# Causal attention in batches: maxima and the last group's attention first, and shared-bank copies between a head's two exponentials

**Profile.** How to read it: one execution, slowest core, us unless ns; L and a number is a source line. 1 busy time by engine, 2 the same in 40 slices (tenths; PEclk the granted TensorE clock), 3 DMA queues, 4 the chain that set the end, 5 groups by cost and what they waited for, 6 DMA issues and landing times. The chain is left out here.

```text
span 4615.5 us, 70998 instructions
## 1 busy us (share of the span) xinstructions
PE 4002.0 (87%) x24296; PEld 2398.7 (52%) x24408; DVE 3213.3 (70%) x4707; ACT 2255.0 (49%) x3512; POOL 1823.0 (39%) x1341
## 2 busy tenths in 40 slices
PE   3877777877997699999999999999985888779999
PEld 1444444444897333333333333333325777679998
DVE  4555555545222477777777777777768999879998
ACT  1444444457664355555555555555542322235554
POOL 1000000004700755555555555555404555434444
PEclk9999999999999699999999999999997999989999
DMA  3111111122322000000000000000001000000000
GB/s 72 30 30 30 29 28 27 31 95 91 118 76 83 8 5 5 5 5 5 5 5 5 5 5 5 6 5 5 1 19 46 0 0 0 0 23 8 8 8 9
DMA packets 87457, 108.77 MB, mean 24 GB/s; under 512 B 14529, under 2 KB 59585, under 8 KB 86593
## 3 DMA queue, kind: packets, MB, share of 16 engines
q1 hardware_dynamic: 78994, 88.34, 8.1%
q0 software_dynamic: 8192, 16.79, 1.3%
HBM read 41.13 MB, written 37.75 MB: 17 GB/s over the span
## 5 line engine op out<-in xcount | busy, mean ns | idle before, releaser
L1709 ACT ACTIVATE c_probs<-c_ps_scores,c_shift,c_key_scale 128x512 f32<-128x512 f32 x1024 | 740.1, 773 | 662.1 <-PE c_ps_scores L1765 662.1
L443 DVE TENSOR_REDUCE a_neg_max<-a_ps_max 128x1 f32<-128x384 f32 (+3 forms) x704 | 428.0, 637 | 308.4 <-PE a_ps_max L571 304.4
L1542 POOL TENSOR_TENSOR c_square<-c_raw 128x512 f32<-128x512 f32 x256 | 287.6, 1123 | 802.0 <-ACT c_raw L1722 801.7
L1765 PE MATMUL c_ps_scores<-c_queries,c_keys 64*128 64x512 f32 x2048 | 579.7, 643 | 15.4 <-issue 15.4
L1779 PE MATMUL c_ps_out<-c_probs,c_v 128*64 128x512 f32 x2048 | 555.7, 621 | 1.2 <-DVE c_outT L1672 1.1
L1549 POOL TENSOR_TENSOR c_inverse<-c_norm,c_power 128x8 f32<-128x8 f32 x256 | 554.3, 2165 | 0.6 <-DVE c_norm L1632 0.6
L1666 DVE RECIPROCAL c_rsum<-c_ps_sum 128x512 f32<-128x512 f32 x128 | 429.7, 3357 | 140.3 <-PE c_ps_sum L1789 139.5
L504 ACT ACTIVATE a_probs<-a_ps_st 128x768 f32<-128x768 f32 x256 | 207.2, 809 | 431.5 <-PE a_ps_st L584 429.9
L1765 PEld LDWEIGHTS c_ps_scores<-c_queries,c_keys 64*128 64x128 f32 x2048 | 154.3, 185 | 374.6 <-ACT c_probs L1709 206.3
L2057 POOL TENSOR_TENSOR d_expd<-d_expd,d_total 128x1024 f32<-128x1024 f32 x128 | 244.7, 1912 | 233.7 <-DVE d_total L2098 233.7
L569 PE MATMUL a_ps_max<-a_heads_k,a_heads_q 128*128 128x128 bf16 (+3 forms) x1006 | 274.9, 309 | 64.3 <-DVE a_neg_max L443 47.8
(11 more groups left out here) (277 smaller groups left out, 8510.4 us busy)
## 6 DMA issues: line engine op xcount, KB each, us to landing
a_heads_q<-a_parts_q SPq DMA_DIRECT2D x192, 64.0 KB
a_heads_k<-a_parts_k SPq DMA_DIRECT2D x192, 64.0 KB
b_sorted_rows<-b_nothing SPq DMA_DIRECT2D x46, 256.0 KB, 3.1
b_w_in<-b_sorted_rows SPq DMA_DIRECT2D x46, 256.0 KB, 2.9
routed_given<-b_w_in SPq DMA_DIRECT2D x46, 256.0 KB, 2.0
out_dram<-x_rows SPq DMA_DIRECT2D x64, 64.0 KB, 1.5
b_w_in<-in_w_W SPq DMA_DIRECT2D x1, 2048.0 KB, 10.2
b_w<-in_w_W SPq DMA_DIRECT2D x8, 256.0 KB
```

The source lines that it names most:

```text
L443: nc.vector.tensor_reduce(neg_max[:, qt, h:h + k], ps_max[:, u % 2, 0:k * cols].rearrange("p (h c) -> p h c", c=cols), AX.X, ALU.max, nega ...
L1542: nc.gpsimd.tensor_tensor(square[i % 2][:, :], raw[i % RAWS][:, :], raw[i % RAWS][:, :], ALU.mult).then_inc(square_ready, 1)
L1709: nc.scalar.activation(probs[pair % 2][:, kt, odd, :], ps_scores[:, 2 * half + odd, :], ACT.Exp, bias=shift[:, h:h + 1], scale=key_scale[p ...
L1765: last = mm(ps_scores[:, 2 * half + odd, :], keys[par][own, pair, kt * P:(kt + 1) * P], queries[par][own, pair, :], start=True, stop=True)
```

**Timings so far.**

- time, median of 3: 4623.67 us (4615.31 to 4627.09)
- profiled execution: its time, its span: 4617.29 us, 4615.5 us
- busy in the span: PE, DVE, ACT, POOL: 87%, 70%, 49%, 39%
- stretch 80 to 1050 us (attention): PE, DVE, ACT busy: 757.73, 543.63, 445.60 us of 970
- granted TensorE clock in that stretch: 0.97
- copies of the shifts (L487), one a batch: 16, the first at 94.4 us, the last at 962.6 us
- first exponentials (L502), one: 597 ns
- second exponentials (L504), one: 809 ns
- reduction of one unit of maxima (L443): 636 ns

**Task.**

```python
def _L0_attn_ref(x, Wq, bq, Wk, bk, Wv, bv, Wo, bo):
    ...
    scores = jnp.einsum('bhqd,bhkd->bhqk', q, k) / math.sqrt(D)
    scores = scores + bias[None]
    scores = jnp.where(causal[None, None], scores, -jnp.inf)
    probs = jax.nn.softmax(scores, axis=-1)
    out = jnp.einsum('bhqk,bhkd->bhqd', probs, v)
    out = out.transpose(0, 2, 1, 3).reshape(B, S, E)
    return out @ Wo.T + bo

x = x + _L0_attn_ref(_layernorm(x, axis=-1), ...)
```

**Modification.** Three maxima, and then the attention of the previous batch's last group, stand ahead of head 0's scores; before, that attention stood inside head 0. TensorE's wait for the shift rows moves from the start of the step to head 0's scores. The later maxima keep their slots. ScalarE does a head's first exponentials where the list has `scores`, and the second where it has `last_scores`, so items that the list has between the two are done between them.

```diff
+MAX_BEFORE = 3
...
-    for kt in range(TILES):
-        put(0, kt // 2, left, ("attend_last", kt))
...
     work, taken = [], 0
+
+    if front and back:
+        taken = MAX_BEFORE
+        work += [("max", u) for u in range(taken)]
+    if left:
+        work += [("attend_last", kt) for kt in range(TILES)]
     for h in range(HEADS):
...
                 upto = (slots.index((h, n)) + 1) * len(MAX_UNITS) // len(slots)
                 work += [("max", u) for u in range(taken, upto)]
-                taken = upto
+                taken = max(taken, upto)
...
-                def exponentials(bb, h):
-                    seen, j = HEADS * bb + h, h // GROUP
+                def first_exponentials(bb, h):
+                    j = h // GROUP
                     if h % GROUP == 0:
 
                         above_zero(act, av_done, GROUPS * bb + j - 1)
-                    dst = probs[j % 2][:, h % GROUP, :]
-                    act.wait_ge(st_a_made, seen + 1)
-                    nc.scalar.activation(dst[:, 0:512], ps_st[:, 0:512], ACT.Exp).then_inc(exp_a_done, 1)
-                    act.wait_ge(st_b_made, seen + 1)
-                    nc.scalar.activation(dst[:, 512:ST_COLS], ps_st[:, 512:ST_COLS], ACT.Exp)\
+                    act.wait_ge(st_a_made, HEADS * bb + h + 1)
+                    nc.scalar.activation(probs[j % 2][:, h % GROUP, 0:512], ps_st[:, 0:512], ACT.Exp).then_inc(exp_a_done, 1)
+
+                def other_exponentials(bb, h):
+                    act.wait_ge(st_b_made, HEADS * bb + h + 1)
+                    nc.scalar.activation(probs[h // GROUP % 2][:, h % GROUP, 512:ST_COLS], ps_st[:, 512:ST_COLS], ACT.Exp)\
                         .then_inc(exp_b_done, 1)
...
-                            exponentials(bb, n)
+                            first_exponentials(bb, n)
+                        if what == "last_scores":
+                            other_exponentials(bb, n)
...
-                    if bb is not None:
-                        pe.wait_ge(max_rows_loaded[1 - par], 32 * (kbb + 1))
                     for what, n in work_of(after, b, bb):
+                        if what == "scores" and n == 0:
+                            pe.wait_ge(max_rows_loaded[1 - par], 32 * (kbb + 1))
```

**After the run.** New time over old: 0.9829, so faster.

The kernel after takes 4542.84 us (median of 4 runs, 4541.16 to 4543.65), the kernel before 4623.05 us in the same comparison: 80.2 us less, a ratio of 0.9829 with a 95% interval of 0.9814 to 0.9844. That is faster than the whole forecast range (4545 to 4604 us). In the profiled executions the span fell from 4615.5 to 4539.2 us, and the attention stage gave nearly all of it: the last addition of attention to X begins at 1011.6 us before and at 937.1 us after, 74.5 us earlier.

What follows compares the result with a forecast made beforehand. The prediction took TensorE as nearest to its limit in the attention stage, the only stage to change. Copies 45 us and batch start 8 us, less 5 us given back, made 48 us less: 4576 us, 8 times in 10 between 4545 and 4604.

Steps and rivals of the forecast that it cites:

- TensorE is the engine that sets the pace, and what it does not wait comes off the step: Attention stage: TensorE is nearest to its limit, busy for 757.7 of 970 us, and the rest is waits.
- The four chains behind the copies: Attention stage: TensorE waits 60.5 us behind evictions of the shared bank; three quarters go, 45 us less.
- Three maxima and the last group's attention, put ahead of the batch's first scores, fill the waits for the shift rows and for the score bank: Start of a batch: early work fills waits of 7.3 us (shift rows) and 12.9 us (score bank), counted as 8 us.
- Maxima issued closer together wait more for VectorE: Maxima through two banks, with 42.2 us of waits for VectorE: closer issue adds waits, 5 us given back.
- The first heads have less work between their exponentials: Heads 0 and 1: fewer maxima to cover their exponentials, counted within the 8 us for the start of a batch.
- the first heads at ScalarE's pace: First heads, stripped of attention and maxima: costs 1 us more per batch than saved, ending at 4640 us; chance of slower 0.04.

**Why the prediction was wrong.**

The direction and the main mechanism were right, the size was not: 48 us were forecast, 80.2 us came (4542.84 us against 4623.05). The main cause of the gain is ScalarE's order. Before, a finished row of the shared bank (xnT, the rounded q and k, outT) waited behind a head's second exponentials, which wait for the head's last scores; k lay so for over 4 us, most of them with ScalarE idle, and TensorE then waited 1.9 us for k's rounding and the VectorE step behind it. With only the exponentials split, so that the copies run between them, the kernel took 4558.81 us, 63.6 us less than before; a step of the pipeline (one batch) at full TensorE clock fell from 56.87 to 52.87 us. The second cause, 1.19 us a step, was no term of the forecast: VectorE's row statistics left the place where TensorE waited behind them.

Step by step:

- **TensorE is the engine that sets the pace, and what it does not wait comes off the step.** Right. VectorE's and ScalarE's busy time in a step hardly changed (33.5 and 27 us), and TensorE's shorter waits became a shorter step.
- **The four chains behind the copies cost 60.5 us of TensorE's waits, three quarters of which go: 45 us.** The mechanism was right, the term undersized; this is the larger miss. Of the 60.5 us, 50.9 went (9.6 stayed, 8.9 of them at the rest of k, where VectorE's step was rightly expected to be waited for still). Three of the four waits were worth more than the idle time that the profile shows: 1.05 us for 0.84 at outT, 0.70 for 0.48 at xnT, 1.05 for 1.02 at the rounded q; the one for the rest of k was worth what it shows. With the copy of outT moved alone, a step fell by 1.04 us: the wait there also takes away the overlap with the matmul before it (0.16 us) and makes the ones behind it 0.05 us longer. Over the stage the gains at the four places make about 57 us (14 x 2.98 + 15 x 1.05). The copies alone came to 63.6 us, 61.1 us of it in the spans of the two traces; there 3.6 us lie in steps with a lower clock or a stop, and 2.0 us behind the stage, and neither is shown to come from the change.
- **Three maxima and the last group's attention, put ahead of the batch's first scores, fill the waits for the shift rows and for the score bank: 8 us.** Wrong in its reason and in size. The wait for the score bank, 0.85 us a step, stands ahead of the scores of head 15, the last of a step, where work moved to the next step's start can't reach it; it was there unchanged. The wait for the shift rows did shrink (7.3 to 1.7 us), but as much came back elsewhere. With the last group's attention ahead of head 0, but no early maxima, the kernel took 4557.72 us, the time of the copies alone: nothing was gained. With the attention and the maxima left where they were and only the row statistics moved to the step's start (and the copies between the exponentials) it took 4542.47 us, the whole gain. The early maxima help because VectorE gets done with them early, so that its 1.3 us of row statistics no longer stand between TensorE and two full banks of maxima; that wait was 1.04 us a batch. The forecast had no term for it, so that part of the gain is luck. The new order alone took 4597.47 us, 25.0 us less; by its step at full clock it is worth 1.19 us, and on top of the copies it brought 16.0 us (4558.81 to 4542.84).
- **Maxima issued closer together wait more for VectorE: 5 us given back.** The cost is real but was outweighed, so the sign of the whole was wrong: TensorE's waits for reduced maxima fell from 42.2 to 30.6 us. With only the copies and the row statistics moved they were 27.2 us, so the early maxima do wait more, by 3.4 us (the third one for 0.34 us in most steps). What made them fall is again the place of the statistics. It is not that VectorE stops less for the rounded q and k: with the copies alone moved those stops of VectorE were gone (13.4 and 16.0 us before), and TensorE still waited 41.5 us for maxima; with the new order alone they stood, and it waited 31.1 us.
- **The first heads have less work between their exponentials.** This happened, in small: TensorE's wait for the first exponentials rose from 12.9 to 19.1 us, by a new wait of 0.32 to 0.42 us ahead of head 1's scores. With the 0.34 us at the third maximum it used up what the filled wait for the shift rows gave (0.54 us in a full-clock step), and no more: the scores of head 1 stand at the same place of the step, within 0.1 us, as with the copies alone. The larger loss that the prediction feared, the first heads at ScalarE's pace, did not come.

In sum, at full clock: 4.01 us a step from the copies and 1.19 us from the statistics, together 5.20 us, which is the measured difference of the steps (56.87 to 51.67 us). The 12 steps after the first addition to X took 62.9 us less, and the start and the end of the stage 11.6 us less, 74.5 us in all. The other 5.7 us of the 80.2 us are not explained: 1.8 us lie behind the stage in the two profiled executions (76.3 us in span), and the rest is within what single executions of the kernel before differ by (4615.31 to 4627.09 us).

The sum started from the matmuls' waits and took only discounts off them, as if they were the most that could be won. For the three waits that ended here they were less than what was won, by 0.03 to 0.22 us each.

**What to carry to other kernels.**

Where one engine serves a critical chain and a bulk job in one queue, look for instructions whose input was ready long before they ran: a split of the bulk job, with the chain's copy in its gap, cost nothing here, as the engine idled there anyway. An engine's work that nobody waits for (here row statistics) still costs when it stands before work on banks that are all full; put it where no bank is wanted. Before you count on filling a wait, look in the timeline where it stands: a total by line does not tell that it lies ahead of the place to which work is moved. And price a wait of TensorE that goes by the distance from start to start around it, not by its idle time alone: for the copy of outT 1.04 us against 0.84.

**What the runs showed of the hardware that was not expected.**

Steps at full clock repeat closely: in the trace of the kernel with the copy of outT moved alone six of them lie between 55.83 and 55.84 us and a seventh at 55.71 us, so that a change of some tenths of a microsecond in a step can be read from one trace, while whole executions of the kernel before differ by up to 14 us (4613.13 to 4627.30 us).

The falls of the clock did not follow how busy TensorE was. It is busy for 81% of a full-clock step before (45.81 of 56.88 us) and 87% after (44.93 of 51.74 us), and the clock fell in 8 of the 12 steps before and in 5 of 12 after. All five after, and five of the eight before, contain a stop of TensorE of over 3 us ahead of a new batch's first matmul: in the kernel before it stood idle for 3.47 us up to 745.87 us, and the granted clock was 0.50 from 746 to 748 us. Five such stops, of 3.0 to 3.6 us each and two steps apart, stand in each of the seven traces; they sum to 17.1 us before and 16.5 us after. What makes them is open: the profile shows no releaser, and no run changed them.
